# Packed low-rank columns, and a new order of the value product, the cumulative products and the exponents

### What is the reference?

```python
q1 = (x @ Wq) * scale;  k1 = x @ Wk;  v = x @ Wv
q2 = (x @ Wqa @ Wqb) * scale;  k2 = softmax(x @ Wka @ Wkb)      # low rank: 64, 64
gk1 = log_sigmoid(x @ Wg1a @ Wg1b + bg1) / 16                    # low rank: 16
gk2 = log_sigmoid(x @ Wg2a @ Wg2b + bg2) / 16                    # low rank: 16
e = softmax(x @ We); mask = one_hot(top_1(e)); fac = e * mask    # 4 experts
o = gla(q1, k1, v, gk1) + sum_e gla(q2 * fac_e, k2 * fac_e, v, gk2 * mask_e)
g = x @ Wga @ Wgb                                                # low rank: 64
o = o * rsqrt(mean(o * o) + eps) * norm_w * (g * sigmoid(g))
x = x + o @ Wo
# gla: per chunk g = cumsum(gk); qg = q * exp(g); kg = k * exp(-g);
#      o = tril(qg kg^T) v + qg S;  S = S * exp(g_last) + (k * exp(g_last - g))^T v
```

### What was edited?

The low-rank weights lose their unused columns: 192 + 16 + 16 instead of 256, with four expert columns behind them, so 228 instead of 260. TensorE computes the value product into bank 1 ahead of the cumulative ones, and the second cumulative product goes to bank 3. ScalarE finishes the sigmoid and squares o before it takes the four exponents; the square goes to the second half of the gates' buffer. VectorE's product of q1 and its exponent moves behind the variance of o. Waits follow the exchanged buffers.

```diff
--- before.py
+++ after.py
@@ -32,6 +32,7 @@
 NE = 4
 SLOTS = 1 + NE
 LORA, GLR = 64, 16
+LOW = 3 * LORA + 2 * GLR
 LN_EPS = 1e-5
 RMS_EPS = 1e-5
 NORMALIZER = 16.0
@@ -86,7 +87,7 @@
         wq_lo, wk_lo, wv_lo, w_in_lo = (sb(n, [P, KC, D], F32R) for n in ("wq_lo", "wk_lo", "wv_lo", "w_in_lo"))
         wo_hi, wo_lo = (sb(n, [P, KC, D], F32R) for n in ("wo_hi", "wo_lo"))
 
-        low_hi, low_lo = (sb(n, [P, KC, 2 * P + NE], F32R) for n in ("low_hi", "low_lo"))
+        low_hi, low_lo = (sb(n, [P, KC, LOW + NE], F32R) for n in ("low_hi", "low_lo"))
         we_s = sb("we_s", [P, KC, NE])
         w_up_hi, w_up_lo = (sb(n, [P, 2, D], F32R) for n in ("w_up_hi", "w_up_lo"))
         g_res_s = sb("g_res_s", [P, KC])
@@ -190,7 +191,7 @@
         o_var = sb("o_var", [P, H])
         o_rs = sb("o_rs", [P, H])
         o_n = q1
-        o_sq = o_n
+        o_sq = gate_l[:, 1, :]
         ctx_bin = o_n[:, :].bitcast(BF16)
 
         ones, mean_of, mean_of_q = mask2[:, 0, :], mask2[:, 1, :], dist[:, :]
@@ -519,7 +520,7 @@
 
             act.wait_ge(s["consts_made"], 1)
             for c0, w, src in ((0, LORA, wqa), (LORA, LORA, wka), (P, LORA, wga), (P + 64, GLR, wg1a),
-                               (P + 96, GLR, wg2a)):
+                               (P + 64 + GLR, GLR, wg2a)):
                 sc.dma_start(w_low[:, :, c0:c0 + w], src.rearrange("(c p) n -> p c n", p=P)).then_inc(s["small_in"], 16)
             for r0, h, src in ((0, 0, wqb), (64, 0, wkb)):
                 sc.dma_start(w_up_rows[r0:r0 + src.shape[0], h, :], src).then_inc(s["small_in"], 16)
@@ -553,8 +554,8 @@
                     sc.copy(hi[:, k, :], stage[k][:, :]).then_inc(s["weights_rounded"], 1)
 
             act.wait_ge(s["centred"], 3 * KC + 1)
-            sc.copy(low_hi[:, :, 0:2 * P], w_low)
-            sc.copy(low_hi[:, :, 2 * P:2 * P + NE], we_s[:, :, :]).then_inc(s["weights_rounded"], 1)
+            sc.copy(low_hi[:, :, 0:LOW], w_low[:, :, 0:LOW])
+            sc.copy(low_hi[:, :, LOW:LOW + NE], we_s[:, :, :]).then_inc(s["weights_rounded"], 1)
             act.wait_ge(s["split_made"], 1)
             act.wait_ge(s["weights_split"], 3 * KC)
 
@@ -626,6 +627,15 @@
                     act.wait_ge(s["g_steps"], 2 * b + 1)
                     sc.activation(sig[:, :], sig[:, :], ACT.Ln, bias=1.0).then_inc(s["g_steps"], 1)
 
+                    act.wait_ge(s["g_steps"], 2 * b + 2)
+                    sc.activation(sig[:, :], sig[:, :], ACT.Exp, scale=-1.0).then_inc(s["sig_made"], 1)
+                    at(act, s["l_lo1_made"], b)
+                    sc.activation(gate_l[0:1, 0, :], gate_l[0:1, 0, :], ACT.Exp, scale=1.0 / NORMALIZER).then_inc(s["lead_made"], 1)
+                if live(c):
+                    summed(act, c)
+                    at(act, s["l_lo2_made"], b)
+                    sc.activation(o_sq[:, :], o[:, :], ACT.Square).then_inc(s["o_sq_made"], 1)
+                if live(b):
                     at(act, s["gt1_made"], b)
                     at(act, s["q1_turned"], b - 1)
                     at(act, s["o_base_turned"], b - 1)
@@ -636,25 +646,15 @@
                     at(act, s["gt2_made"], b)
                     at(act, s["q2_turned"], b - 1)
                     at(act, s["kt2_made"], b - 1)
-                    sc.activation(e2p[:, :], bank[1][:, :], ACT.Exp)
-                    sc.activation(e2m[:, :], bank[1][:, :], ACT.Exp, scale=-1.0).then_inc(s["gt2_exped"], 1)
-                    act.wait_ge(s["g_steps"], 2 * b + 2)
-                    sc.activation(sig[:, :], sig[:, :], ACT.Exp, scale=-1.0).then_inc(s["sig_made"], 1)
-                    at(act, s["l_lo1_made"], b)
-                    sc.activation(gate_l[0:1, 0, :], gate_l[0:1, 0, :], ACT.Exp, scale=1.0 / NORMALIZER).then_inc(s["lead_made"], 1)
-                if live(c):
-                    summed(act, c)
-                    at(act, s["o_turned"], c - 1)
-                    at(act, s["qt1_made"], b)
-                    sc.activation(o_sq[:, :], o[:, :], ACT.Square).then_inc(s["o_sq_made"], 1)
-                if live(b):
+                    sc.activation(e2p[:, :], bank[3][:, :], ACT.Exp)
+                    sc.activation(e2m[:, :], bank[3][:, :], ACT.Exp, scale=-1.0).then_inc(s["gt2_exped"], 1)
                     at(act, s["v_made"], b)
                     at(act, s["kvd_made"], b - 2)
                     at(act, s["hot_rs_made"], b)
-                    sc.mul(v[:, pb, :], bank[3][:, :], rs2[:, pb:pb + 1])
+                    sc.mul(v[:, pb, :], bank[1][:, :], rs2[:, pb:pb + 1])
                     at(act, s["kv1_made"], b - 1)
                     for e in range(NE):
-                        last = sc.mul(v_e[:, e, :], bank[3][:, :], onehot_rs[:, e:e + 1])
+                        last = sc.mul(v_e[:, e, :], bank[1][:, :], onehot_rs[:, e:e + 1])
                     last.then_inc(s["v_copied"], 1)
                 if live(b):
                     at(act, s["dec_made"], b)
@@ -815,7 +815,7 @@
 
                     at(pe, s["xn_lo_made"], b)
                     for k in range(KC):
-                        last = times(bank[1][:, 0:2 * P + NE], xn_hi, xn_lo, low_hi, low_lo, k)
+                        last = times(bank[1][:, 0:LOW + NE], xn_hi, xn_lo, low_hi, low_lo, k)
                     last.then_inc(s["low_made"], 1)
                 if live(c):
                     at(pe, s["q1_t_made"], c)
@@ -869,21 +869,22 @@
                     at(pe, s["o_base_t_made"], c)
                     turn(4, o_base_t).then_inc(s["o_base_turned"], 1)
                 if live(b):
+                    at(pe, s["l_made"], b)
+                    for k in range(KC):
+                        last = times(bank[1][:, :], xn_hi, xn_lo, wv_hi, wv_lo, k)
+                    last.then_inc(s["v_made"], 1)
                     at(pe, s["l_hi1_made"], b)
                     mm(bank[0][:, :], cum_mat1[:, :], gate_hi[:, 0, :], start=True, stop=False)
                     at(pe, s["l_hi2_made"], b)
-                    mm(bank[1][:, :], cum_mat2[:, :], gate_hi[:, 1, :], start=True, stop=False)
+                    if live(c):
+                        summed(pe, c, NE)
+                    at(pe, s["k1_copied"], b)
+                    mm(bank[3][:, :], cum_mat2[:, :], gate_hi[:, 1, :], start=True, stop=False)
                     at(pe, s["l_lo1_made"], b)
                     mm(bank[0][:, :], cum_mat1[:, :], gate_lo[:, 0, :], start=False, stop=True).then_inc(s["gt1_made"], 1)
                     at(pe, s["l_lo2_made"], b)
-                    mm(bank[1][:, :], cum_mat2[:, :], gate_lo[:, 1, :], start=False, stop=True).then_inc(s["gt2_made"], 1)
-
-                    if live(c):
-                        summed(pe, c, NE)
-                    at(pe, s["k1_copied"], b)
-                    for k in range(KC):
-                        last = times(bank[3][:, :], xn_hi, xn_lo, wv_hi, wv_lo, k)
-                    last.then_inc(s["v_made"], 1)
+                    mm(bank[3][:, :], cum_mat2[:, :], gate_lo[:, 1, :], start=False, stop=True).then_inc(s["gt2_made"], 1)
+
                     at(pe, s["k2_subbed"], b)
                     at(pe, s["q1_copied"], b)
                 if live(c):
@@ -929,7 +930,7 @@
                     at(pe, s["gt1_exped"], b)
                     turn(0, kt2).then_inc(s["k2_turned"], 1)
                     at(pe, s["qt1_made"], b)
-                    at(pe, s["v_copied"], b)
+                    at(pe, s["gt2_exped"], b)
                     turn(3, e1p).then_inc(s["q1_turned"], 1)
                     at(pe, s["kt1_made"], b)
                     at(pe, s["state_added"], b - 1)
@@ -947,7 +948,7 @@
                     turn(7, o_n).then_inc(s["o_turned"], 1)
                 if live(a):
                     at(pe, s["x1_made"], a)
-                    at(pe, s["gt2_exped"], a - 1)
+                    at(pe, s["v_copied"], a - 1)
                     turn(1, x1).then_inc(s["xn_turned"], 1)
                 if live(b):
                     at(pe, s["q2_t_made"], b)
@@ -1069,9 +1070,9 @@
                 then(ve.scalar_tensor_tensor(w_z[64:P, 1, :], w_z[64:P, 1, :].bitcast(F32), lo_rows[64:P, 1:2],
                                              w_z_rows[64:P, z, :], ALU.mult, ALU.add))
             dve.wait_ge(s["weights_rounded"], 3 * KC + 2)
-            ve.tensor_tensor(low_lo[:, :, 0:2 * P], w_low, low_hi[:, :, 0:2 * P].bitcast(F32), ALU.subtract)
-            then(ve.tensor_tensor(low_lo[:, :, 2 * P:2 * P + NE], we_s[:, :, :],
-                                  low_hi[:, :, 2 * P:2 * P + NE].bitcast(F32), ALU.subtract))
+            ve.tensor_tensor(low_lo[:, :, 0:LOW], w_low[:, :, 0:LOW], low_hi[:, :, 0:LOW].bitcast(F32), ALU.subtract)
+            then(ve.tensor_tensor(low_lo[:, :, LOW:LOW + NE], we_s[:, :, :],
+                                  low_hi[:, :, LOW:LOW + NE].bitcast(F32), ALU.subtract))
 
             dve.wait_ge(s["small_in"], 16 * SMALL)
```

(12 more changed lines are left out.)

### What does the profiler show before the change?

How to read it: one execution, slowest core, us unless ns; L and a number is a source line. 1 busy time by engine, 2 the same in 40 slices (tenths; PEclk the granted TensorE clock), 3 DMA queues, 4 the chain that set the end, 5 groups by cost and what they waited for, 6 DMA issues and landing times.

```text
span 2270.0 us, 49193 instructions
## 1 busy us (share of the span) xinstructions
PE 2197.9 (97%) x15855; PEld 1662.0 (73%) x15855; DVE 1988.9 (88%) x4440; ACT 1364.6 (60%) x2719; POOL 1089.4 (48%) x888
## 2 busy tenths in 40 slices
PE   5499999999999999999999999999999999999997
PEld 3377777777777777777777777777777777777775
DVE  5788988988988988898898898898898889889885
ACT  1466666665665665665666666666565566566653
POOL 4544544545444544544554454544554454455442
PEclk9699999999999999999999999999999999999998
DMA  4233233233233223323323323323322332332330
GB/s 127 42 43 36 37 46 44 27 45 46 26 44 46 27 43 46 28 42 46 33 37 46 40 31 45 46 25 44 46 26 43 46 27 42 46 29 41 46 19 10
DMA packets 51186, 91.52 MB, mean 40 GB/s; under 512 B 15252, under 2 KB 15348, under 8 KB 51160
## 3 DMA queue, kind: packets, MB, share of 16 engines
q1 hardware_dynamic: 46112, 89.60, 31.5%
q10 hardware_dynamic: 5048, 1.59, 0.3%
HBM read 57.22 MB, written 16.78 MB: 33 GB/s over the span
## 4 chain that ended last, share of the span: by engine, by line
PE 95%; DVE 3%; issue 0%; ACTq 0%; POOL 0%; ACT 0%; DMA 0%; POOLq 0%; DVEq 0%
PE pair_r L752 11%; PE pair_r L754 10%; PE pair_r L753 10%; PE pair_a L767 6%; PE pair_a L904 5%; PE pair_o L746 4%; PE pair_o L962 3%; PE pair_r L790 3%; PE pair_r L746 3%; PE pair_o L775 3%; PE pair_o L782 3%; PE pair_o L963 3%; PE pair_o L966 3%; PE pair_a L798 3%; PE pair_o L805 2%; PE pair_o L897 2%
## 5 line engine op out<-in xcount | busy, mean ns | idle before, releaser
L467 POOL TENSOR_TENSOR gate_lo<-gate_l,gate_hi 128x512 fp32r<-128x512 f32 x128 | 163.9, 1303 | 301.7 <-ACT gate_hi L615 301.7
L453 POOL TENSOR_TENSOR rs_a<-var_a,minus_half 128x2 f32<-128x2 f32 x64 | 45.0, 704 | 385.1 <-DVE var_a L1129 385.1
L573 ACT CAST xhat_hi<-pair_o 128x512 fp32r<-128x512 f32 x64 | 37.4, 585 | 234.4 <-PE pair_o L746 234.4
L657 ACT ACTIVATE v_e<-pair_r,onehot_rs 128x512 f32<-128x512 f32 x256 | 155.0, 689 | 14.5 <-PE pair_a L904 13.3
L499 POOL TENSOR_TENSOR state<-state,dec_first 128x1280 f32<-128x1280 f32 x64 | 149.4, 2335 | 14.0 <-DVE dec_first L1314 9.8
L475 POOL TENSOR_TENSOR kt<-k,e1m 128x512 f32<-128x512 f32 x64 | 83.8, 1310 | 136.2 <-ACT e1m L635 136.2
L597 ACT ACTIVATE gate_l<-gate_l 128x1024 f32<-128x1024 f32 x64 | 67.9, 1061 | 110.2 <-DVE gate_l L1163 110.2
L485 POOL TENSOR_TENSOR o_rs<-o_var,minus_half 128x8 f32<-128x8 f32 x64 | 128.7, 2010 | 6.9
L483 POOL TENSOR_TENSOR o<-o,g_silu 128x512 f32<-128x512 f32 x64 | 81.9, 1279 | 100.8 <-ACT q L649 100.8
L904 PE MATMUL pair_a<-v_e,kt 128*64 128x256 f32 x1024 | 125.4, 387 | 3.5 <-DVE o L1231 3.5
L904 PEld LDWEIGHTS pair_a<-v_e,kt 128*64 128x64 f32 x1024 | 68.0, 137 | 79.0 <-issue 47.6
(11 more groups left out here) (382 smaller groups left out, 7766.4 us busy)
## 6 DMA issues: line engine op xcount, KB each, us to landing
ctx<-in_ctx SPq DMA_DIRECT2D x64, 512.0 KB, 3.6
xs<-in_x SPq DMA_DIRECT2D x64, 256.0 KB, 3.7
depool_last<-depool SPq DMA_DIRECT2D x64, 256.0 KB, 11.2
out<-x_late SPq DMA_DIRECT2D x64, 256.0 KB, 2.2
k<-e1m SPq DMA_DIRECT2D x128, 2.0 KB, 1.7
ctx<-in_L_xattn_W_in SPq DMA_DIRECT2D x1, 1024.0 KB, 6.3
k<-gate_l SPq DMA_DIRECT2D x64, 2.0 KB, 1.7
q<-in_L_ffn_Wq SPq DMA_DIRECT2D x2, 256.0 KB, 7.6
```

The source lines that it names most:

```text
L467: g.tensor_tensor(gate_lo[:, z, :], gate_l[:, z, :], gate_hi[:, z, :].bitcast(F32), ALU.subtract).then_inc(s[lo], 1)
L657: last = sc.mul(v_e[:, e, :], bank[3][:, :], onehot_rs[:, e:e + 1])
```

### How long did it take before?

| | before |
|---|---|
| median of 3 runs | 2268.08 us (2267.24 to 2268.49) |
| profiled execution, its own time | 2271.72 us |
| its span | 2270.0 us |
| mean granted TensorE clock | 0.986 |
| TensorE matmul busy | 2197.9 us, 97% |
| VectorE busy | 1988.9 us, 88% |
| ScalarE busy | 1364.6 us, 60% |
| GpSimd busy | 1089.4 us, 48% |
| chain that ended last, by engine | PE 95%, DVE 3% |

### What was expected?

The prediction took TensorE, 97% busy, to set the pace. 62 full tiles times 0.48 us of stall, 30 us, less 7 to 11 saved, gave about +20 us: 2287 us, range 2255 to 2315.

### Faster or slower?

Slower: a run takes 7.0% more time than it did.

| | before | after |
|---|---|---|
| median | 2268.18 us (4 runs, 2267.24 to 2268.49) | 2426.18 us (4 runs, 2423.92 to 2431.57) |
| ratio | | 1.0701, 95% interval 1.0685 to 1.0717 |
| span of the profiled execution | 2270.0 us | 2425.8 us |
| mean granted TensorE clock | 0.986 | 0.977 |

A forecast was written before the change was run, and what follows sets the result against it.

The forecast's parts named there:

- the exponents start 3.2 us later: ScalarE's exponents, behind the value product and the square of o, start near 1050.75 instead of 1047.49.
- The cause named beside it, the sum of o: ScalarE squares o ahead of the exponents, and the sum this needs is complete only at 1050.14.
- GpSimd's late list costs half a microsecond a tile through o_rs: GpSimd, in order, starts 3.2 us later; o_rs ends near 1057.8 instead of 1055.97, stalling TensorE 0.5 us a tile.
- its stall, at the turn of kt1: TensorE's turn of kt1, at 1058.66, waits for the state that VectorE adds near 1059.1; 0.5 us a tile.
- the forecast sum: GpSimd's kt1, key product, gated o and o_rs, then VectorE's state near 1059.1, laid against TensorE's kt1 turn at 1058.66.
- the narrower low-rank product saves 7 to 11 us: TensorE's low-rank matmuls, 228 columns for 260, save at most 0.014 us each, 0.17 us a tile, 7 to 11 in all.
- a product under 260 columns might run at the plain f32 rate, near 2500 us: TensorE's twelve narrower fp32r matmuls cost 3.6 us more a tile, 230 us in all; chance one in seven.

### Why the direction was right and the size wrong

**The main cause.** The loss of 158 us is VectorE and GpSimd blocking each other. The change moved ScalarE's square of o ahead of the exponents, ScalarE waits there for the sum of o (2.36 us in a tile), and GpSimd's products of k and of the keys' exponent begin 3.2 us later, and that of o 2.3 us. There they meet VectorE's products whose two operands lie in SBUF. The engines then take turns: e2p (q2 times its exponent) grew from 0.69 to 1.78 us, kt (the routed keys, kt2) from 0.74 to 1.76, the normed o (o_n) from 0.95 to 1.49, and GpSimd's two products, of the keys' exponent and of o, from 1.28 to 1.82 and 1.73 us. With these three and e1p (q1 times its exponent) reading one operand from PSUM, all orders and waits kept and one wait more, the kernel took 2258.4 us instead of 2426.2; its values were other ones, so that is a test of the time alone. The other way round, one wait that made GpSimd's products as late in the kernel before, with nothing else changed, brought it from 2267.5 to 2379.8 us.

**That the exponents start 3.2 us later: right.** Forecast was 3.26 us later (1050.75 for 1047.49); measured, 3.22 us. The cause named beside it, the sum of o, holds: with TensorE's old order put back the kernel still took 2428.8 us, with ScalarE's order put back as well 2257.7 us.

**That GpSimd's late list costs half a microsecond a tile through o_rs: wrong, and the step that failed.** The prediction pushed GpSimd's list 3.2 us back and left every duration of VectorE and GpSimd as it was: it put their growth at nothing, where about 2.8 us a tile was measured on VectorE. It forecast that the normed o would wait 0.9 us for o_rs and TensorE 0.48 us for the state. In the changed kernel VectorE does not wait there for o_rs; it comes late itself, and TensorE waits mostly further up, 1.21 us for the pooled context and 0.60 us for the state, and only 0.32 us where the forecast had its stall, at the turn of kt1. The lateness alone is free: with the four products reading from PSUM GpSimd was just as late, and the kernel was 9 us faster than before. VectorE then did sit idle before the normed o, but for 0.30 us and not 0.9, and TensorE's turn of kt1 did not wait. Two durations in the forecast sum seem already to have held blocking: in that run o_rs took 1.65 us and not 2.02, and the normed o 0.69 us and not 0.95. So the time came out slower, as forecast, by luck: the path that the forecast gave for it cost nothing.

**That the narrower low-rank product saves 7 to 11 us: right in kind, at or below its lower end.** Twelve matmuls went from 1.45 to 1.34 us, 7 us over 64 tiles; the packing alone measured 2262.2 against 2267.5 us, 5 us less, ratio 0.9967 (0.9953 to 0.9982, which is 4 to 11 us).

**That a product under 260 columns might run at the plain f32 rate, near 2500 us: did not come.** Its matmuls start 0.11 us apart.

**What the profile before could have told.** Three VectorE products were too long for their size. Decay_w, 128x128, took 0.94 us, longer than the 0.69 us of a 128x512 product with a PSUM operand; e1p and the normed o took 0.91 and 0.95 us. VectorE and then GpSimd in the timeline before:

```profile
1044.49 0.91 DVE L1211 TENSOR_TENSOR decay_w<-decay_w,in_past 128x128 f32<-128x128 f32 x1
...
1050.89 0.86 DVE L1241 TENSOR_TENSOR e1p<-q,e1p 128x512 f32<-128x512 f32 x1
```

```profile
1043.97 2.57 POOL L467 TENSOR_TENSOR gate_lo<-gate_l,gate_hi 128x512 fp32r<-128x512 f32 x2 [4.64 <-ACT gate_hi L615]
...
1049.92 1.28 POOL L479 TENSOR_TENSOR e2m<-k_exp,e2m 128x512 f32<-128x512 f32 x1
```

In these rows, decay_w began at 1044.49 and ended at 1045.40, just after the first of GpSimd's two gate remainders (two take 2.57 us from 1043.97, so the first ends near 1045.3). E1p ran 0.55 us past the end of GpSimd's key product at 1051.20. The Trainium skill, page "SBUF — State Buffer", section "🎯 Summary: rules for kernel authors", says that a VectorE instruction with two SBUF inputs and a GpSimd instruction that reads SBUF run one after the other. By that rule a GpSimd list that moves 3 us must be laid again over VectorE's list; the trace agrees, with about 2.8 us of growth in a tile. It does not agree for every GpSimd instruction: o_rs, 2.02 us for 128x8 elements, let VectorE's e2p and kt run inside it at 0.69 and 0.74 us, in the kernel with both old orders put back.

### What carries over to other kernels?

Before moving GpSimd work in time, mark in VectorE's list which instructions have both operands in SBUF, and check that GpSimd's new place lies over those that read PSUM or reduce. A blocked instruction looks busy, not idle, so compare the mean length of one group with another of the same shape: an excess is a sign of blocking. Where the collision can't be moved, an operand that is still in PSUM takes it away, as the kernel with four such operands showed.

### What was not expected of the hardware?

A `tensor_scalar` of 128x8 elements took 1.05 us in the mean of the changed kernel, and 0.17 us in a tile of the kernel before with GpSimd held back, where it began just as a GpSimd product ended; so a tiny instruction is held too, here for most of a microsecond. The blocking is not a sharing of rate: a VectorE product of 512 columns ended about 0.55 us after GpSimd's instruction (e1p before at 1051.75 for 1051.20, e2p after at 1049.25 for 1048.70), though the first had begun 0.97 us after the start of that instruction and the second 0.59 us. The loss is in the main no matter of TensorE's clock: the kernel before with GpSimd held back lost 112 us at a granted clock of 0.988, above the 0.986 of before. Whether the 0.977 of the changed kernel has a small part in the rest is not shown.
